# Projecting x unnormalised in a gated cross-attention block

## Chip, cores and metric

One core of a Trainium2 chip. The metric is the device time of one execution in microseconds (us), lower is better; the median of the runs shown is used.

## What is computed

32 sequences of 128 tokens with 128 features. A block of cross-attention with 16 heads of 64, then a feed-forward block, each added to x behind a gate. Everything is fp32.

```python
def _layernorm(x, axis=-1, eps=1e-05):
    m = jnp.mean(x, axis=axis, keepdims=True)
    v = jnp.var(x, axis=axis, keepdims=True)
    return (x - m) / jnp.sqrt(v + eps)

# cross-attention, q = layernorm(x), k = v = ctx
qh = split_heads(q @ Wq)
kh = split_heads(k @ Wk)
vh = split_heads(v @ Wv)
dots = jnp.einsum('bhid,bhjd->bhij', qh, kh) * SCALE
dots = jnp.where(mask[:, None, None, :], mask_value, dots)
dots = jnp.where(causal[None, None, :, :], mask_value, dots)
attn = jax.nn.softmax(dots, axis=-1)
out = jnp.einsum('bhij,bhjd->bhid', attn, vh)
out = out.transpose(0, 2, 1, 3).reshape(b, n, h * d)
return out @ Wo + bo

# feed-forward: two linear layers, weights rounded to 8 bits, plus 2 * B(A x)
h = qat_lora_linear(hidden_states, W_fc, b_fc, A_fc, B_fc)
h = jax.nn.gelu(h, approximate=False)
h = qat_lora_linear(h, W_proj, b_proj, A_proj, B_proj)

x = x + jnp.tanh(g_xattn[0]) * xattn(_layernorm(x), ctx, ctx, ..., mask)
x = x + jnp.tanh(g_ffn[0]) * ffn(_layernorm(x), ...)
```

## The kernel before

Each engine has its own instruction stream, written out by hand, with semaphores between them. The unit of work is a batch (one sequence), and each engine runs a function `slot(i, c)` for batch 4i+c: batches 0 and 1 are written out (`LEAD`), batches 2 to 13 come from a loop of three turns with four slots (`BODY`), the rest is written out again, with fillers between the steps that prepare the feed-forward weights (`quantise`, `turn_range`, `turn_max`) and begin the feed-forward (`group_stats`, `turn_x`, `ups`).

TensorE (PE), one slot (L875): the scores of batch b (L822, 32 products into the four banks A0 to A3); two of four groups of transposes of the softmax of batch b-1 (`turn_probs`, L837); the output projection of batch b-2 (L867); the other two groups; six jobs, four of them Q and K features of the next pair of batches (`project_qk`, L779), two of them V of this batch (`project_v`, L787); and attention times V of batch b-1 (`attend`, L855). Projections are made from fp32 values split into a high and a low part (`tT_hi`, `tT_lo` for x and ctx, `Wq_hi`, `Wq_lo` and so on), three products each (L768 to L770).

x and ctx go through in pairs of batches. ctx arrives already transposed (`CT`) and POOL splits it (`ctx_split`, L239: a copy, then a subtraction, 128x256 each). x arrives by rows in `X`. For each pair DVE takes mean and variance (`pair_stats`, L458), POOL raises to -0.5 (`pair_rstd`, L221), DVE normalises into `xn` (`pair_norm`, L472), PE transposes twice at the end of odd slots (`turn`, L772, into bank A2, after the copy of v out of it), ACT copies the high part (`turn_hi`, L354) and DVE subtracts (`turn_lo`, L484). POOL also adds the gated bias to X (`pair_resid`).

Softmax: DVE adds the mask bias to the scores and takes the minimum per row in one custom operation for each head (`mask_max`, L508, the instruction at L517), with the constant 1.0 as its factor; ACT exponentiates (`exps`, L363); DVE inverts the sums (`inverse`, L522); POOL multiplies (`normalise`, L233). In a slot, `inverse(.., 3)` of batch b-1 stands on DVE behind the first eight heads of batch b, and `normalise(.., 3)` of batch b-1 is the first thing on POOL, behind the `ctx_split` of the slot before. ACT copies groups 0 and 2 of the transposed softmax and the projected Q and K (`qk_copy`, L358), DVE groups 1 and 3, the head outputs and V (`v_copy`, L490).

The start: DMAs are issued from two queues, SP's (L173 to L195) and ACT's (L338 to L343), in the order of the lines. PE warms up on `ident` (L922), computes the two LoRA products B(A) (`lora_ba`, L927), transposes pair 0, projects K and Q of pair 0, one bank per feature (`FIRST_BANKS`), and computes the scores of batch 0 in two halves (L965, L972), V of batch 0 (L975), then `slot(0, 0)` and `slot(0, 1)`. ACT makes the high parts of the weights, DVE and POOL the low parts. ACT copies features 0, 2, 4 and 6 of pair 0 and all of the first half of pair 1.

Of the kernel before, what the change touches and what calls it, by code (L numbers as in the profile page):

```python
# [20 lines left out]
BIG = 2.0 ** 127  # L21
# [35 lines left out]
def build(nc, x, ctx, mask, g_xattn, g_ffn, Wq, Wk, Wv, Wo, bo, W_fc, b_fc, W_proj, b_proj, lora, out):  # L57
    st = ExitStack()
    with st:
# [3 lines left out]
        def sem(name):  # L63
# [22 lines left out]
        power = sb("power", [P, 4])  # L86
        Wq_hi = sb("Wq_hi", [P, INNER], F32R)
# [14 lines left out]
        factors = sb("factors", [RANK, 2 * (P + FF)])  # L102
        Wl = sb("Wl", [P, 2, FF])
# [13 lines left out]
        xn2 = (xn[:, :].rearrange("p a t -> p (a t)"), CT[:, 0:4 * P])  # L117
# [3 lines left out]
            for n in ("A0", "A1", "A2", "A3", "T0", "T1", "O0", "O1"))  # L121
# [3 lines left out]
        FIRST_TURN, TURN_1, FIRST_V = A0, T1, (T0, O0)  # L125
        LORA = (A1, A3)
        TURN_X = (O1, O1, O1, O0, O1, O0, O1, O0)

        (ld_wq0, ld_wq1, ld_wk0, ld_wk1, ld_x0, ld_x1, ld_x2, ld_c0, ld_c1, ld_c2, ld_mask0, ld_mask, ld_wv0,
         ld_wv1, ld_wo, ld_bias, ld_gate, ld_ffn, ld_bfc, ld_lora) = (sem(n) for n in (  # L130
             "ld_wq0", "ld_wq1", "ld_wk0", "ld_wk1", "ld_x0", "ld_x1", "ld_x2", "ld_c0", "ld_c1", "ld_c2",
             "ld_mask0", "ld_mask", "ld_wv0", "ld_wv1", "ld_wo", "ld_bias", "ld_gate", "ld_ffn",
             "ld_bfc", "ld_lora"))

        (ident_set, consts_set, w_hi, wq_lo, wk_lo0, wk_lo1, wv_hi, wv_lo, gates_ready, wo_ready,
         gbias_ready, lora_done, lora_out, wprep, wmax_turned, w1_hi_ready,
         w12_ready) = (sem(n) for n in (
             "ident_set", "consts_set", "w_hi", "wq_lo", "wk_lo0", "wk_lo1", "wv_hi", "wv_lo",
             "gates_ready", "wo_ready", "gbias_ready", "lora_done", "lora_out",
# [31 lines left out]
        def _(sp):  # L171
            maskb_v = mask.rearrange("(a b) j -> a (b j)", a=1)
            sp.dma_start(CT[:, 0:2 * P], ctx[:, 0:2 * P]).then_inc(ld_c0, 16)  # L173
            sp.dma_start(Wk_raw[:, 0:HALF], Wk[:, 0:HALF]).then_inc(ld_wk0, 16)
            sp.dma_start(Wk_raw[:, HALF:], Wk[:, HALF:]).then_inc(ld_wk1, 16)
            sp.dma_start(maskb[:, 0:4 * P], maskb_v[:, 0:4 * P].to_broadcast([P, 4 * P]))\
                .then_inc(ld_mask0, 16)
            sp.dma_start(Wv_raw[:, 0:HALF], Wv[:, 0:HALF]).then_inc(ld_wv0, 16)
            sp.dma_start(CT[:, 2 * P:4 * P], ctx[:, 2 * P:4 * P]).then_inc(ld_c1, 16)
# [15 lines left out]
            sp.dma_start(bfc[:, :], b_fc).then_inc(ld_bfc, 16)  # L195
# [13 lines left out]
        def _(pool):  # L209
            pool.memset(ident[:, :], 0.0).then_inc(ident_set, 1)  # L210
            pool.memset(causal[:, :], 0.0).then_inc(consts_set, 1)
            pool.memset(power[:, :], -0.5).then_inc(consts_set, 1)
# [14 lines left out]
            def pair_resid(i, c):  # L227
                pool.wait_ge(ln_done, 2 * i + c + 1)
# [865 lines left out]
```

## Time and profile before

| | us |
|---|---|
| median of 3 runs | 453.32 |
| lowest, highest | 453.2, 453.56 |
| the profiled execution's own time | 453.68 |
| its span in the trace | 451.9 |
| PE busy | 442.4 (98%) |
| DVE busy | 342.3 (76%) |
| ACT busy | 330.1 (73%) |
| POOL busy | 198.8 (44%) |

The span runs from the first to the last instruction. Busy times are sums of instruction records; on PE a record includes the pipeline, so records of neighbours overlap and the distance between two starts is what an instruction costs. "Idle before" is how long an engine stood still ahead of an instruction, with what released it.

### The profile page before, as it was taken

How to read it: one execution, taken by the hardware profiler on the slowest of the kernel's cores; microseconds unless marked ns; L12 is line 12 of the kernel's file. 1: busy time of each engine (PE TensorE's matmuls, PEld its weight loads, DVE VectorE, ACT ScalarE, POOL GpSimd, SP SyncE). 2: the span in 40 equal slices, each digit the busy share in tenths (PEclk: the TensorE clock that was granted, in tenths of full speed). 3: DMA queues.
4: the chain of work that ended last, by engine and by line, in shares of the span. 5: the costliest groups of instructions: out<-in, count | busy, mean ns of one | idle time of the engine just before them, and what ended most of it. 6: DMA issues, size and time to landing. Idle time of an engine off the chain costs nothing.

```text
span 451.9 us, 13485 instructions
## 1 busy us (share of the span) xinstructions
PE 442.4 (98%) x4472; PEld 409.1 (91%) x4472; DVE 342.3 (76%) x1681; ACT 330.1 (73%) x1280; POOL 198.8 (44%) x221
## 2 busy tenths in 40 slices
PE   6989999999999999999999999999999999999997
PEld 5879999999999999999999999999999998899897
DVE  3878878878787878788878787878879889745541
ACT  4698777777777778888877777877777778645531
POOL 2465454435453535353544444464545445413420
PEclk9899999999999999999999999999999999999999
DMA  6910000000000000000000000000000000001101
GB/s 212 396 65 2 1 4 1 1 0 0 0 0 0 0 0 1 2 1 2 2 2 1 3 1 2 2 1 2 1 3 2 2 2 2 1 0 48 43 30 71
DMA packets 4548, 10.31 MB, mean 23 GB/s; under 512 B 896, under 2 KB 1920, under 8 KB 4240
## 3 DMA queue, kind: packets, MB, share of 16 engines
q1 hardware_dynamic: 3744, 8.39, 4.9%
q10 hardware_dynamic: 752, 1.26, 0.8%
q8 instruction: 28, 0.46, 0.4%
q14 instruction: 24, 0.20, 0.1%
HBM read 7.56 MB, written 2.10 MB: 21 GB/s over the span
## 4 chain that ended last, share of the span: by engine, by line
PE 93%; DVE 2%; DMA 2%; issue 1%; POOL 1%; ACTq 0%; ACT 0%; POOLq 0%; DVEq 0%
PE A L822 13%; PE O L855 13%; PE T L837 13%; PE O L867 12%; PE A L768 11%; PE A L770 11%; PE A L769 11%; PE T L1028 6%; DMA prob<-in_L_xattn_Wq 2%; DVE prob L517 1%; POOL prob L236 1%; PE A L776 1%; PE O L997 1%; DVE v L492 1%; PE O L918 0%
## 5 line engine op out<-in xcount | busy, mean ns | idle before, releaser
L236 POOL TENSOR_TENSOR prob<-prob,invsum 128x512 f32<-128x512 f32 x128 | 134.7, 1056 | 191.6 <-DVE invsum L525 191.6
L366 ACT ACTIVATE prob<-prob,rowmin 128x128 f32<-128x128 f32 x512 | 198.4, 396 | 0.0
L517 DVE CUSTOM_DVE_ANT_0 prob<-A,bias 128x128 f32<-128x128 f32 x512 | 113.1, 286 | 17.8 <-PE A L822 17.2
L366 ACT ACTIVATION_READ_ACCUMULATOR prob<-prob,rowmin 128x1 f32 x512 | 100.2, 196 | 0.0
L375 ACT ACTIVATE probT<-T 128x512 f32<-128x512 f32 x64 | 37.7, 589 | 78.1 <-PE T L837 78.0
L837 PE MATMUL T<-ident,prob 128*128 128x128 f32 x512 | 68.8, 276 | 1.1 <-POOL prob L236 1.0
L822 PE MATMUL A<-qk 64*128 64x128 f32 x1024 | 66.0, 278 | 1.4 <-ACT qk L360 0.7
L822 PEld LDWEIGHTS A<-qk 64*128 64x128 f32 x1024 | 59.7, 188 | 7.0 <-issue 5.1
L360 ACT ACTIVATE qk<-A 128x512 f32<-128x512 f32 x120 | 64.3, 586 | 1.0 <-PE A L770 0.6
L855 PEld LDWEIGHTS O<-probT,v 128*64 128x64 f32 x1024 | 55.2, 137 | 9.6 <-issue 8.9
L855 PE MATMUL O<-probT,v 128*64 128x128 f32 x1024 | 63.2, 276 | 0.4 <-DVE tT_lo L712 0.4
L867 PE MATMUL O<-Wo_sb,headT 128*128 128x128 f32 x512 | 62.9, 275 | 0.0
L837 PEld LDWEIGHTS T<-ident,prob 128*128 128x128 f32 x512 | 56.4, 141 | 5.7 <-POOL prob L236 1.8
L492 DVE COPY v<-A 128x512 f32<-128x512 f32 x62 | 42.5, 686 | 24.9 <-PE A L770 23.9
L867 PEld LDWEIGHTS O<-Wo_sb,headT 128*128 128x128 f32 x512 | 60.0, 192 | 0.1
L538 DVE COPY headT<-O 128x512 f32<-128x512 f32 x64 | 43.8, 690 | 11.0 <-PE O L855 9.9
L531 DVE COPY probT<-T 128x512 f32<-128x512 f32 x64 | 43.6, 681 | 2.3 <-PE T L837 2.3
L517 DVE DVE_READ_ACCUMULATOR2_ANT rowmin<- 128x1 f32 x512 | 42.6, 83 | 0.0
L443 ACT ACTIVATE v<-A,bfc 128x512 f32<-128x512 f32 x32 | 21.7, 689 | 22.3 <-PE A L770 22.1
L768 PE MATMUL A<-tT_hi,Wq_hi 128*128 128x256 f32 x120 | 35.9, 300 | 0.0
L768 PE MATMUL A<-tT_hi,Wk_hi 128*128 128x256 f32 x120 | 33.4, 279 | 0.0
L769 PE MATMUL A<-tT_lo,Wq_hi 128*128 128x256 f32 x120 | 33.4, 278 | 0.0
(163 smaller groups left out, 735.9 us busy)
## 6 DMA issues: line engine op xcount, KB each, us to landing
CT<-in_ctx SPq DMA_DIRECT2D x1, 1792.0 KB, 11.5
out<-X SPq DMA_DIRECT2D x7, 256.0 KB, 2.0
X<-in_x SPq DMA_DIRECT2D x1, 1664.0 KB, 15.5
prob<-in_L_xattn_Wk SPq DMA_DIRECT2D x2, 256.0 KB, 4.8
prob<-in_L_xattn_Wq ACTq DMA_DIRECT2D x2, 256.0 KB, 7.8
Wo_sb<-in_L_xattn_Wo SPq DMA_DIRECT2D x1, 512.0 KB, 12.1
maskb<-in_mask_BxS_bf SPq DMA_DIRECT2D x1, 448.0 KB, 15.9
CT<-in_ctx SPq DMA_DIRECT2D x2, 128.0 KB, 5.5
```

Of the source, the lines that this page charges most:

```text
L236: pool.tensor_tensor(pr, pr, invsum[:, c % 2, 4 * g:4 * g + 4].unsqueeze(2) .to_broadcast([P, 4, P]), ALU.mult).then_inc(prob_done, 1)
L360: act.activation(qk[:, c % 2, j], bank[:, :].rearrange("p (a t) -> p a t", a=2), ACT.Copy).then_inc(qk_out, 1)
L366: e = act.activation(prob[:, c % 2, h, :], prob[:, c % 2, h, :], ACT.Exp, bias=rowmin[:, c % 2, h:h + 1], scale=-1.0, accum_out=rowsum[:, ...
L492: dve.tensor_copy(v[:, c % 2, w // 2, 512 * (w % 2):512 * (w % 2) + 512], bank[:, :])\
L517: m = dve.tensor_tensor_reduce(prob[:, c % 2, h, :], A[g][:, n * P:n * P + P], bias[:, c % 2, :], 1.0, FMAX, ALU.add, ALU.min, rowmin[:, c ...
L768: pe.matmul(dst, w_hi, m_hi, start=True, stop=False)
L769: pe.matmul(dst, w_hi, m_lo, start=False, stop=False)
L770: return pe.matmul(dst, w_lo, m_hi, start=False, stop=True)
L822: m = pe.matmul(A[2 * (j // 4) + e][:, j % 4 * P:j % 4 * P + P], qk[rows, par, j, 0, q], qk[rows, par, j, 1, q], start=True, stop=True)
L837: t = pe.transpose(T[g % 2][:, n * P:n * P + P], prob[:, c % 2, 4 * g + n, :], ident[:, :])
L855: m = pe.matmul(O[j // 4][DH * e:DH * e + DH, j % 4 * P:j % 4 * P + P], v[:, par, r, col:col + DH], probT[:, place(j, e), :], start=True, ...
L867: m = pe.matmul(O0[:, 0:P], headT[:, j * P:j * P + P], Wo_sb[:, j, :], start=(j == 0), stop=(j == FEATS - 1))
```

## The change

x is no longer normalised before the projection. The query of a row is (x - mean) Wq / std. The mean is taken out of the weights: `centre` is a matrix of -SCALE on the diagonal plus SCALE/128 everywhere, and `centre_wq` multiplies it into Wq on PE, two products of 128x512. 1/std goes into `mask_max` as a column of factors in place of the constant 1.0. `BIG`, the mask's bias, becomes 2^118.

The host hands over `xc`, x and ctx of each pair side by side, both transposed, beside x by rows; so x is loaded twice (2.1 MB more). POOL's `split` now covers both (128x512). `xn`, `turn`, `turn_hi`, `pair_norm` and `turn_lo` are gone from the loop, and pair statistics and the bias on X are made one pair ahead instead of two.

The start is reordered: Wq first on both queues, then x and ctx of pair 0 and Wk; Q before K on PE; POOL splits Wv before pair 1; of the four first copies of pair 1 DVE makes two (`second_copy`), ACT two (`second_copies`). The gates and the bias on X are made inside `slot(0, 1)`. In slot 1 ACT's copies stand ahead of exponentials.

The LoRA factors come in four transfers late on SP's queue instead of one early on ACT's, their products are made in the slots of batches 24 and 25, in bank O1, and DVE adds them from there. `weight_1_hi` moves from batch 22 to 26, `weight_1_lo` from 23 to 27, `weight_2` from 26 to 28. The statistics of the feed-forward have tiles of their own.

```diff
-            sp.dma_start(CT[:, 0:2 * P], ctx[:, 0:2 * P]).then_inc(ld_c0, 16)
-            sp.dma_start(Wk_raw[:, 0:HALF], Wk[:, 0:HALF]).then_inc(ld_wk0, 16)
+            sp.dma_start(Wq_raw[:, 0:HALF], Wq[:, 0:HALF]).then_inc(ld_wq0, 16)
+            sp.dma_start(XC[:, 0:4 * P], xc[:, 0:4 * P]).then_inc(ld_xc0, 16)
             sp.dma_start(Wk_raw[:, HALF:], Wk[:, HALF:]).then_inc(ld_wk1, 16)
+            sp.dma_start(Wv_raw[:, 0:HALF], Wv[:, 0:HALF]).then_inc(ld_wv0, 16)
...
-            sp.dma_start(CT[:, 4 * P:], ctx[:, 4 * P:]).then_inc(ld_c2, 16)
+            sp.dma_start(XC[:, 8 * P:16 * P], xc[:, 8 * P:16 * P]).then_inc(ld_xc2, 16)
             sp.dma_start(Wo_sb[:, :, :], Wo.rearrange("p (q d) -> p q d", d=P)).then_inc(ld_wo, 16)
-            sp.dma_start(X[:, 6 * P:], x[:, 6 * P:]).then_inc(ld_x2, 16)
+            sp.dma_start(X[:, 6 * P:], x[:, 6 * P:]).then_inc(ld_x1, 16)
+            sp.dma_start(XC[:, 16 * P:], xc[:, 16 * P:]).then_inc(ld_xc3, 16)
             sp.dma_start(maskb[:, 4 * P:], ...)
...
-            act.dma_start(X[:, 0:2 * P], x[:, 0:2 * P]).then_inc(ld_x0, 16)
-            act.dma_start(factors[:, :], lora).then_inc(ld_lora, 16)
-            act.dma_start(Wq_raw[:, 0:HALF], Wq[:, 0:HALF]).then_inc(ld_wq0, 16)
             act.dma_start(Wq_raw[:, HALF:], Wq[:, HALF:]).then_inc(ld_wq1, 16)
-            act.dma_start(X[:, 2 * P:6 * P], x[:, 2 * P:6 * P]).then_inc(ld_x1, 16)
+            act.dma_start(Wk_raw[:, 0:HALF], Wk[:, 0:HALF]).then_inc(ld_wk0, 16)
+            act.dma_start(X[:, 0:6 * P], x[:, 0:6 * P]).then_inc(ld_x0, 16)
             act.dma_start(Wv_raw[:, HALF:], Wv[:, HALF:]).then_inc(ld_wv1, 16)
...
-                keys, of = (slice(None), c % 2, slice(2 * P, 4 * P)), bass.ds((4 * i + 2 * c) * P, 2 * P)
-                pool.tensor_copy(tT_hi[keys], CT[:, of]).then_inc(ctx_hi, 1)
+                of = bass.ds((2 * i + c) * (4 * P), 4 * P)
+                pool.tensor_copy(tT_hi[:, c % 2], XC[:, of]).then_inc(t_hi, 1)
...
+            wk_split()
             pair_rstd(0, 0)
-            wk_split()
-            pair_rstd(0, 1)
-            pool.wait_ge(ln_done, 2)
-            pool.wait_ge(ld_c1, 16)
-            ctx_split(0, 1)
             wv_split(0)
             wv_split(1)
+            pool.wait_ge(ld_xc1, 16)
+            split(0, 1)
             slot(0, 0)
...
+            def second_copies():
+                for j in range(2):
+                    act.wait_ge(qk_done, FEATS + j + 1)
+                    act.activation(qk[:, 1, j], A[j][:, :].rearrange("p (a t) -> p a t", a=2),
+                                   ACT.Copy).then_inc(qk_out, 2)
...
                     m = dve.tensor_tensor_reduce(prob[:, c % 2, h, :], A[g][:, n * P:n * P + P],
-                                                 bias[:, c % 2, :], 1.0, FMAX, ALU.add, ALU.min,
+                                                 bias[:, c % 2, :], rstd[:, k:k + 1], FMAX, ALU.add, ALU.min,
                                                  rowmin[:, c % 2, h:h + 1])
...
+            def first_slot():
+                mask_max(0, 0, 1)
+                mask_max(0, 0, 2)
+                mask_max(0, 0, 3)
+                batch_bias(0, 1)
+                inverse(0, 0, 0)
+                inverse(0, 0, 1)
+                second_copy(2)
+                second_copy(3)
+                values_copy(0, 0, 0)
+                values_copy(0, 0, 1)
+                inverse(0, 0, 2)
...
+            def add_lora(n):
+                dve.wait_ge(wprep, 12)
+                dve.wait_ge(lora_ready, n + 1)
+                dve.scalar_tensor_tensor(out=Wt[:, n, :], in0=O1[:, :], scalar=LORA_SCALE,
+                                         in1=Wt[:, n, :], op0=ALU.mult, op1=ALU.add)\
+                    .then_inc(wprep, 1)
...
-                if c % 2 == 1 and pair_there(i, c, 2):
-                    pe.wait_ge(v_out, 2 * (4 * i + c) + 1)
-                    turn(i, c // 2 + 2, A2)
...
             pe.wait_ge(ident_set, 2)
-            warm(6)
-            pe.wait_ge(ld_lora, 16)
-            for n in range(2):
-                lora_ba(n)
-            pe.wait_ge(ln_done, 1)
-            first_turn(FIRST_TURN)
+            warm(8)
+            pe.wait_ge(consts_set, 5)
+            centre_wq(0)
+            centre_wq(1)
+            pe.wait_ge(t0_lo, 1)
             pe.wait_ge(w_hi, 1)
             for j in range(4):
-                first_project(Wk_hi, Wk_lo, j, 2 * P, range(2))
+                first_project(Wq_hi, Wq_lo, j, 0, range(2))
+            pe.wait_ge(wq_lo, 1)
+            for j in range(4):
+                first_project(Wq_hi, Wq_lo, j, 0, range(2, 3))
+            pe.wait_ge(w_hi, 2)
             pe.wait_ge(wk_lo0, 1)
             for j in range(4):
-                first_project(Wk_hi, Wk_lo, j, 2 * P, range(2, 3))
...
+                first_project(Wk_hi, Wk_lo, j, 2 * P).then_inc(qk_done, 1)
...
-            fillers = {16: turn_range, 17: turn_max, 31: lambda: turn_x(0), 32: lambda: turn_x(1)}
+            fillers = {16: turn_range, 17: turn_max, 24: lambda: lora_ba(0), 25: lambda: lora_ba(1),
+                       31: lambda: turn_x(0), 32: lambda: turn_x(1)}
```

## Rows read from the trace of the kernel before

**Rows 1.** The page: busy times, the chain that ended last, one costly group
```profile
PE 442.4 (98%) x4472; PEld 409.1 (91%) x4472; DVE 342.3 (76%) x1681; ACT 330.1 (73%) x1280; POOL 198.8 (44%) x221
...
PE 93%; DVE 2%; DMA 2%; issue 1%; POOL 1%; ACTq 0%; ACT 0%; POOLq 0%; DVEq 0%
...
L517 DVE CUSTOM_DVE_ANT_0 prob<-A,bias 128x128 f32<-128x128 f32 x512 | 113.1, 286 | 17.8 <-PE A L822 17.2
```

**Rows 2.** Groups of PE instructions: count | busy us, mean ns | idle before
```profile
L776 PE MATMUL A<-ident,xn 128*128 128x128 f32 x28 | 5.4, 274 | 0.0
```

**Rows 3.** Timeline of PE, 60 to 120 us: start us, us, instruction; scores only
```profile
60.19 2.06 PE L822 MATMUL A<-qk 64*128 64x128 f32 x32
...
71.90 2.06 PE L822 MATMUL A<-qk 64*128 64x128 f32 x32
...
83.82 2.06 PE L822 MATMUL A<-qk 64*128 64x128 f32 x32
...
95.56 2.06 PE L822 MATMUL A<-qk 64*128 64x128 f32 x32
...
107.52 2.06 PE L822 MATMUL A<-qk 64*128 64x128 f32 x32
```

**Rows 4.** Timeline of PE, the start
```profile
4.51 1.12 PE L929 MATMUL A<-factors 16*128 16x512 f32 x2
...
5.48 1.05 PE L932 MATMUL A<-factors 16*128 16x128 f32 x8
...
10.62 0.36 PE L918 MATMUL O<-tT_hi,Wq_hi 128*128 128x256 f32 x1 [2.34 <-DVE Wq_lo L596]
...
15.15 1.16 PE L822 MATMUL A<-qk 64*128 64x128 f32 x16
...
18.76 1.16 PE L822 MATMUL A<-qk 64*128 64x128 f32 x16 [0.67 <-DVE qk L607]
...
21.34 0.28 PE L768 MATMUL A<-tT_hi,Wq_hi 128*128 128x256 f32 x1
...
25.02 2.06 PE L822 MATMUL A<-qk 64*128 64x128 f32 x32 [0.69 <-ACT qk L360]
...
36.50 2.06 PE L822 MATMUL A<-qk 64*128 64x128 f32 x32
```

**Rows 5.** Timeline of ACT, DVE and POOL, the start
```profile
9.12 0.63 ACT L348 ACTIVATE Wq_hi<-prob 128x512 fp32r<-128x512 f32 x1 [1.80 <-DMA prob<-in_L_xattn_Wq]
...
9.78 0.69 DVE L596 SCALAR_TENSOR_TENSOR Wq_lo<-prob,Wq_hi 128x512 fp32r<-128x512 f32 x1 [2.00 <-ACT Wq_hi L348]
...
10.34 1.28 POOL L265 TENSOR_TENSOR Wk_lo<-prob,Wk_hi 128x512 fp32r<-128x512 f32 x1 [5.07 <-ACT Wk_hi L348]
```

**Rows 6.** Groups of DVE instructions: count | busy us, mean ns | idle before
```profile
L665 DVE TENSOR_SCALAR Wt<-Wf,wscale 128x512 f32<-128x512 f32 x2 | 0.9, 456 | 0.0
...
L667 DVE TENSOR_SCALAR Wt<-Wt 128x512 f32<-128x512 f32 x2 | 0.8, 395 | 0.0
```

**Rows 7.** Timeline of POOL and PE, at the start of batch 6
```profile
83.86 0.73 POOL L247 TENSOR_TENSOR tT_lo<-CT,tT_hi 128x256 fp32r<-128x256 f32 x1 [0.19 <-POOL tT_hi L244]
...
87.22 1.04 POOL L236 TENSOR_TENSOR prob<-prob,invsum 128x512 f32<-128x512 f32 x1 [2.63 <-DVE invsum L525]
...
88.53 1.04 PE L837 MATMUL T<-ident,prob 128*128 128x128 f32 x8
```

**Rows 8.** DMA issues: KB each, median us to landing; and one issue's time
```profile
prob<-in_L_xattn_Wk SPq DMA_DIRECT2D x2, 256.0 KB, 4.8
...
maskb<-in_mask_BxS_bf SPq DMA_DIRECT2D x1, 448.0 KB, 15.9
...
9.05 0.77 SPq L191 DMA_DIRECT2D maskb<-in_mask_BxS_bf  x1
```

**Rows 9.** Stretches: busy by engine, granted clock, DMA share, GB/s
```profile
12.00:13.00 1.00, 1.00 (x7) 1.00 (x7) 0.96 (x5) 1.00 (x3) 0.46 (x1) 0.50 0.75 303
...
16.00:18.00 2.00, 2.00 (x20) 1.73 (x17) 1.52 (x10) 0.97 (x2) 2.00 (x3) 1.00 1.05 442
```

More of the change, by code:

```diff
@@ L392, in slot @@
                     probT_copy(i, c - 1, 2)
+                second = isinstance(i, int) and 4 * i + c == 1
+                if second:
+                    jobs(i, c, (0, 1))
+                    probT_copy(i, c - 1, 2)
                 if there(i, c):
                     exps(i, c, 1)
-                if there(i, c - 1) and pair_there(i, c, 1):
+                if there(i, c - 1) and pair_there(i, c, 1) and not second:
                     probT_copy(i, c - 1, 2)
@@ L551, in slot @@
                 if there(i, c):
-                    if not first:
-                        mask_max(i, c, 0)
+                    mask_max(i, c, 0)
                     mask_max(i, c, 1)
-                    if first:
-                        turn_lo(0, 1, TURN_1)
                 if there(i, c - 1):
                     inverse(i, c - 1, 3)
+                if second:
+                    pair_stats(0, 1)
                 if there(i, c - 1):
@@ L575, in slot @@
                     add_y(i, c - 2)
-                soon = first or not pair_there(i, c, 1)
+                soon = not pair_there(i, c, 1)
                 if there(i, c):
@@ L809, in scores @@
                 r, par = c % 2, c // 2 % 2
-                if half[0] == 0 and not (isinstance(i, int) and 4 * i + c == 0):
+                if half[0] == 0 and isinstance(i, int) and 4 * i + c == 1:
+                    pe.wait_ge(qk_out, FEATS + 4)
+                elif half[0] == 0 and not (isinstance(i, int) and 4 * i + c == 0):
                     if pair_there(i, c - 1, 1):
@@ L870, in project @@
                     m.then_inc(y_done, 1)
-            filler_read = {16: (wprep, 3), 17: (wprep, 5), 31: (f_lo, 1), 32: (f_lo, 2)}
+            filler_read = {16: (wprep, 3), 17: (wprep, 5), 24: (wprep, 13), 25: (wprep, 14),
+                           31: (f_lo, 1), 32: (f_lo, 2)}
             def slot(i, c, filler=None):
                 jobs = pair_there(i, c, 1)
-                if there(i, c) and not (isinstance(i, int) and 4 * i + c == 0):
+                if isinstance(i, int) and 4 * i + c == 1:
+                    scores(0, 1, range(4))
+                    pe.wait_ge(qk1_dve, 2)
+                    scores(0, 1, range(4, FEATS))
+                elif there(i, c) and not (isinstance(i, int) and 4 * i + c == 0):
                     scores(i, c)
@@ L972, in _ @@
             scores(0, 0, range(4, FEATS))
-            for n in range(2):
-                pe.wait_ge(wv_lo, n + 1)
-                project_v(0, 0, n, FIRST_V[n])
+            pe.wait_ge(wv_lo, 2)
+            project_v(0, 0, 1, FIRST_V[1])
             for c in range(LEAD):
@@ L980, in _, with lora_ba @@
                     slot(i, c)
+            def lora_ba(n):
+                pe.wait_ge(ld_lora, 80)
+                if n == 0:
+                    m = pe.matmul(O1[:, :], Afc[:, :], BfcT[:, :], start=True, stop=True)
+                else:
+                    for c in range(CHUNKS):
+                        m = pe.matmul(O1[:, c * P:c * P + P], Apr[:, c * P:c * P + P], BprT[:, :],
+                                      start=True, stop=True)
+                m.then_inc(lora_ready, 1)
             def turn_range():
```

292 lines of the change are left out of this document (126 added, 166 removed).

## The prediction

> **What bounds the kernel now.** I read the page first: TensorE (PE) is busy for 98% of the span, VectorE (DVE) for 76%, ScalarE (ACT) for 73%, GpSimd (POOL) for 44%, and the chain that ended last lies on PE for 93% of the span [rows 1]. So outside the ends of the kernel only PE work counts. The timeline of PE says the same at close range: one batch is one slot of PE work, and from one slot's scores (L822) to the next nothing waits. A slot in which two transposes of xn are issued (L776, odd batches) lasts 11.92 and 11.96 us (71.90 to 83.82, 95.56 to 107.52), one without them 11.71 and 11.74 us [rows 2, 3]. The start is different. The scores of batch 0 begin only at 15.15 us, batch 1 at 25.02, batch 2 at 36.50 [rows 4], where a PE that never waited would have come far sooner: here DMA landings, copies and splits decide. I therefore count the steady slots by PE's work and the start by chains.
>
> **1. Turning x in the loop (removed).** Per pair, two 128x128 transposes leave PE, one 256-wide copy leaves ACT, and two normalisations and one 256-wide subtraction leave DVE. There are 28 such transposes, 14 pairs [rows 2]. PE pays (11.92 + 11.96 - 11.71 - 11.74)/2 = 0.22 us a pair (not the 0.27 us of a record, since records overlap) [rows 3]. One pair falls into batch 1, which I count with the start; 13 x 0.22 = **2.8 us saved**. What leaves ACT and DVE lay beside PE and saves nothing.
>
> **2. LoRA products (moved).** The two products used to fill PE's wait for data in the start. They now stand in the slots of batches 24 and 25, on the path. The first took 5.48 - 4.51 = 0.97 us, the second 1.05 us by its row [rows 4]: **2.0 us added**. DVE's `add_lora` (one 512-wide operation, about 0.69 us [rows 5]) takes the place of two quantising steps of similar length. Behind it stand inverse and the copy of v, which the next scores await; the steps around it move with PE's slot, so I cost it at nothing. Without that cover it would cost up to 0.7 us twice.
>
> **3. 1/std in the masking (an unseen cost).** The 512 masking operations keep their form, but the scalar becomes a column in SBUF instead of a constant. The trace has no such pair for this operation. The nearest is a 512-wide tensor_scalar: 395 ns with two constants (L667), 456 ns with one column and one constant (L665) [rows 6]. So between 0 and 61 ns each; below nothing is excluded, since the operands only grow. I take 0, because the operation already streams two tensors and pays 0.22 us per head (113.1/512) [rows 1], and keep 61 ns for the range. In a steady slot even that is hidden: eight heads are masked before the inverse that releases `normalise(.., 3)`, 8 x 0.061 = 0.49 us, while that normalise ended at 88.26 and PE's use of it, the second half of the group of eight turns begun at 88.53, comes at about 88.97, 0.7 us later [rows 7]. In the start, where DVE is on the chain, it costs about 1 us.
>
> **4. The split on POOL (wider).** It now covers x and ctx: 512 wide instead of 256. The subtraction goes from 0.73 us to 1.28 us [rows 5, 7]; with some 0.25 us for the wider copy the split ends 0.8 us later, at about 85.4 instead of 84.59. Behind it is queued `normalise(.., 3)` at 87.22, which waited 2.63 us for DVE [rows 7]. **0**, except in batch 27, where `weight_1_lo` (1.28 us) is moved behind a split: I put **0.1 us** there. The split waits for the last V product of the pair as before.
>
> **5. The start, by chain.** What held it before was mainly Wq: it landed at 9.12 (ACT waited 1.80 us for it), then copy, split, and PE went on at 10.62 [rows 4, 5]. Now Wq's two halves are first on both queues. Wk's halves, second and third on their queue and each of the same 256 KB, landed 4.8 us after issue in the middle [rows 8]. For a block that is first on its queue I take 3.4 us, a landing at 4.1, and with two such blocks at a time 6.0 for the block of x and ctx and 8.0 for Wk's second half. Then:
> PE warms up until about 5.0; two centring products (128x512 fp32, 0.97 us each as the LoRA product of that shape) end at 6.95; they wait for nothing and cost nothing, since x and ctx aren't split before then. DVE's two 512-wide steps on x and ctx end at 7.3. PE starts projecting at 7.3 with Wq (8 products, 0.12 us each), needs Wq_lo at 8.0 and Wk_lo at 8.7, and ends the first four features at 10.2. ACT reaches Wk's second half at 8.6, POOL's split of it (1.28 us) ends at 9.9, so PE goes on to 11.7 without a gap. **Scores of batch 0: 11.7 instead of 15.15.** This includes that PE no longer idles for 2.34 us before 10.62 [rows 4], after which its clock was granted at 0.50 from 12 to 13 us, the lower of its two levels (1.2 GHz), against 1.00 from 16 on [rows 9].
> DVE masks four heads (0.9 us) and copies features 5 and 7 (0.7 each), to 15.0: second scores at 15.0 instead of 18.76. POOL: Wk_lo, 1/std at 12.8, two splits of Wv to 15.3, the split of pair 1 (2.1 us) to 17.4: jobs of batch 0 at 17.4 instead of 21.34, 2.8 us long. Of their four copies two are now DVE's, so the scores of batch 1 begin at 20.3 instead of 25.02 [rows 4]. In batch 1 the turns wait as before for inverse and normalise (some 0.9 us of waits in all), and the last copy of v stands on DVE behind the inverse of a group of exponentials that ACT ends only at 31.0: scores of batch 2 at 31.9 instead of 36.50. **Saved: 4.6 us.** Bounds: 2.5 us, if the x and ctx block lands 1 us later and the columns of part 3 cost 1 us; 6 us, if every landing is 1 us sooner and the waits in batch 1 vanish.
>
> **The sum.** -2.8 + 2.0 + 0.1 - 4.6 = -5.3 us. The profiled execution took 453.68 us around a span of 451.9; the median is 453.32. The span should come to 446.6 and the median to **448.0 us**. What is late next is the same as now: PE, in every slot.
>
> **Rivals.**
> (a) The data are late. The order of the queues changes, but x is loaded twice, and the block of x and ctx might land at 9.1, as Wq did. Then projection starts at 10.4 instead of 7.3 and 3.1 us of the 4.6 are lost: 453.32 - 1.5 - 2.8 + 2.1 = 451.1 us. For it: Wq's slow landing before, when other transfers shared the engines. Against: it is second in its queue, and everything needed before it is four blocks long.
> (b) The second copy of x holds up the rest of the mask. Some 2.1 MB more are queued ahead of it. Before, it landed at 25.0 (issued 9.05, 15.9 us [rows 8]). At the 442 GB/s that the engines moved from 16 to 18 us [rows 9] they take 4.75 us: 29.7, and DVE asks for it before batch 2, at 31.8. If it lands at 34, the stall is 2.2 us: 450.2 us. My chance from these rows is 1 in 20.
> The Trainium skill, "DMA: Bandwidth & Descriptors", section "Where 436 GB/s comes from", says that a transfer from HBM is held to about 358 GB/s per core. By that page the copy would take an estimated 5.9 us, the mask would land at 30.9, and I would give the stall 1 chance in 8. The rows of this trace are above that rate, so I keep to them.
> (c) Slower: the masking operation with a column scalar loses more than the nearest row shows. It decides from the point where eight of them use up 0.7 us, 90 ns each. At 150 ns each, normalise comes 0.5 us late in each of 29 slots: +14.5 us, and with the 2 us of the start 453.3 - 5.3 + 16.5 = about 464 us. For it: every head of every batch passes through it; against it: 61 ns in the nearest rows.
> (d) The turns were cover. The transposes go, but PE waits as long for the copy of v or for ACT: 453.32 + 2.1 - 4.6 = 450.8 us. Against it: slots without turns, with the same copies, run at 11.7 us and show no wait.
>
> **How the numbers follow.** Forecast, with its own bounds 446.0 to 449.8: 0.66. (a) 0.14, (b) 0.05, (c) 0.07, (d) 0.05; 0.03 for a start that gains nothing and LoRA on top, about the time of before. The range from 445.8 to 451.2 holds the forecast and (a), (b), (d) for the most part. About 0.2% (0.9 us) is what a measurement of this kernel can tell from no change. Faster by more than that: 0.66 + 0.14 + 0.05 + 0.05 less a little for the upper ends, 0.87; within it 0.05; slower 0.08.
>
> **What the changed profile would show.** Slots of odd batches at 11.7 us like the even ones, no L776 group; two slots at 24 and 25 near 12.7 us; masking still near 0.22 us per head; POOL idle before normalise(.., 3) in steady slots about 0.8 us shorter and PE still without waits; first scores at 11.7, batch 2 at 31.9 us; no stretch at the lower clock after 7 us. I am wrong if batch 2 starts after 34, if DVE waits for the mask, or if PE waits for L236 in every slot.

## The result, and the profile after

| | before | after |
|---|---|---|
| median, same chip | 453.41 us (453.2 to 453.56) | **455.98 us** (455.38 to 456.19) |
| ratio, 95% interval | | 1.0055 [1.0037, 1.0072] |
| profiled execution, its span | 453.68, 451.9 us | 455.38, 453.4 us |

The changed kernel is 0.55% slower, 455.98 us; 448.0 us was forecast, and the time lies outside the range of 445.8 to 451.2. From the page of the changed kernel: the busy times, the chain that ended last, and the masking group, the counterparts of [rows 1].

```profile
PE 444.5 (98%) x4448; PEld 407.1 (90%) x4448; DVE 349.0 (77%) x1635; ACT 325.0 (72%) x1260; POOL 209.2 (46%) x223
...
PE 89%; DVE 6%; POOL 2%; DMA 1%; issue 1%; ACT 0%; SPq 0%; DVEq 0%; ACTq 0%; POOLq 0%
...
L518 DVE CUSTOM_DVE_ANT_0 prob<-A,bias,rstd 128x128 f32<-128x128 f32 x512 | 144.0, 348 | 19.1 <-PE A L825 18.2
```

PE has 24 instruction records fewer (32 of turns gone, 28 in the loop and four in the start; four of the centring and four of the longer warm-up added, as each of these fp32 products leaves two records), and yet 2.1 us more busy time. DVE's share of the chain went from 2% to 6%. The masking operation went from 286 to 348 ns. All three will be needed.

Next, PE's timeline of the changed kernel, scores only (start us, us, instruction), the counterpart of [rows 3, 4]. The first two lines are the halves of batch 0, then come batches 1, 2, 3 and 4, then 24, 25, 26, 28 and 29.

```profile
11.58 1.16 PE L825 MATMUL A<-qk 64*128 64x128 f32 x16
...
15.55 1.16 PE L825 MATMUL A<-qk 64*128 64x128 f32 x16 [0.48 <-DVE qk L621]
...
20.41 2.06 PE L825 MATMUL A<-qk 64*128 64x128 f32 x32
...
33.45 2.06 PE L825 MATMUL A<-qk 64*128 64x128 f32 x32 [0.42 <-DVE v L491]
...
45.27 2.06 PE L825 MATMUL A<-qk 64*128 64x128 f32 x32
...
57.09 2.06 PE L825 MATMUL A<-qk 64*128 64x128 f32 x32
...
294.11 2.06 PE L825 MATMUL A<-qk 64*128 64x128 f32 x32
...
307.13 2.06 PE L825 MATMUL A<-qk 64*128 64x128 f32 x32
...
320.18 2.06 PE L825 MATMUL A<-qk 64*128 64x128 f32 x32
...
343.82 2.06 PE L825 MATMUL A<-qk 64*128 64x128 f32 x32
...
356.43 2.06 PE L825 MATMUL A<-qk 64*128 64x128 f32 x32 [0.30 <-DVE v L491]
```

Cut at the starts of scores, the two spans compare like this; the lengths are differences of start times in the two traces:

| stretch | before | after | measured | forecast |
|---|---|---|---|---|
| to the scores of batch 2 | 36.50 | 33.45 | -3.05 | -4.6 |
| batches 2 to 23 | 260.69 | 260.66 | -0.03 | -2.4 |
| batches 24, 25 (LoRA) | 23.70 | 26.07 | +2.37 | +1.8 |
| batches 26, 27 | 23.63 | 23.63 | 0.0 | -0.1 |
| batch 28 | 11.73 | 12.61 | +0.88 | 0 |
| batches 29, 30 | 20.88 | 21.54 | +0.66 | 0 |
| from batch 31 to the end | 74.77 | 75.43 | +0.66 | 0 |
| span | 451.9 | 453.4 | +1.50 | -5.3 |

The loss has no single place: every row is worse than forecast, by 6.8 us in all. The row to look at is the second. The turns are gone, and odd slots are now as long as even ones, but **both are 11.82 us long** (45.27 to 57.09), where slots without turns used to take 11.71 to 11.74 [rows 3]. The 22 slots give back by 0.1 us each what the turns had freed, and PE waits for nothing in them.

### The profile page after: what moved, and what is told of

Read it like the earlier page. It is cut to its first block, busy times and chain, and to the rows that moved or that the text cites. A ratio compares the mean times of both kernels' runs of the same rounds, so it can differ in the third digit from the quotient of the medians.

```text
span 453.4 us, 13327 instructions
## 1 busy us (share of the span) xinstructions
PE 444.5 (98%) x4448; PEld 407.1 (90%) x4448; DVE 349.0 (77%) x1635; ACT 325.0 (72%) x1260; POOL 209.2 (46%) x223
## 4 chain that ended last, share of the span: by engine, by line
PE 89%; DVE 6%; POOL 2%; DMA 1%; issue 1%; ACT 0%; SPq 0%; DVEq 0%; ACTq 0%; POOLq 0%
PE A L825 13%; PE T L840 12%; PE O L858 12%; PE O L870 12%; PE A L779 11%; PE A L781 11%; PE A L780 10%; PE T L1031 6%; DVE prob L518 2%; DMA prob<-in_L_xattn_Wk 1%; DVE v L491 1%; POOL prob L249 1%; PE O L1000 1%; DVE xn L713 0%; ACT prob L373 0%
## 5 line engine op out<-in xcount | busy, mean ns | idle before, releaser
L518 DVE CUSTOM_DVE_ANT_0 prob<-A,bias,rstd 128x128 f32<-128x128 f32 x512 | 144.0, 348 | 19.1 <-PE A L825 18.2
L373 ACT ACTIVATION_READ_ACCUMULATOR prob<-prob,rowmin 128x1 f32 x512 | 98.7, 193 | 0.0
L858 PEld LDWEIGHTS O<-probT,v 128*64 128x64 f32 x1024 | 55.2, 137 | 12.4 <-issue 11.7
L367 ACT ACTIVATE qk<-A 128x512 f32<-128x512 f32 x116 | 62.7, 585 | 3.3 <-PE A L781 2.6
L781 PE MATMUL A<-tT_hi,Wk_lo 128*128 128x256 f32 x120 | 34.0, 283 | 0.0
## 6 DMA issues: line engine op xcount, KB each, us to landing
maskb<-in_mask_BxS_bf SPq DMA_DIRECT2D x1, 448.0 KB, 20.0
```

Source lines behind the costliest of these rows:

```text
L367: act.activation(qk[:, c % 2, j], bank[:, :].rearrange("p (a t) -> p a t", a=2), ACT.Copy).then_inc(qk_out, 1)
L373: e = act.activation(prob[:, c % 2, h, :], prob[:, c % 2, h, :], ACT.Exp, bias=rowmin[:, c % 2, h:h + 1], scale=-1.0, accum_out=rowsum[:, ...
L518: m = dve.tensor_tensor_reduce(prob[:, c % 2, h, :], A[g][:, n * P:n * P + P], bias[:, c % 2, :], rstd[:, k:k + 1], FMAX, ALU.add, ALU.min ...
L781: return pe.matmul(dst, w_lo, m_hi, start=False, stop=True)
L858: m = pe.matmul(O[j // 4][DH * e:DH * e + DH, j % 4 * P:j % 4 * P + P], v[:, par, r, col:col + DH], probT[:, place(j, e), :], start=True, ...
```

## The experiments

Each ratio is to the kernel before, timed on the same chip in the same sitting. The changed kernel stands at 1.0055; 0.1% is 0.45 us.

**A constant in place of the 1/std column.** The changed kernel, with 1.0 for the column in the masking operation, so that its scores are not divided by the standard deviation.

```diff
-  bias[:, c % 2, :], rstd[:, k:k + 1], FMAX, ALU.add, ALU.min,
+  bias[:, c % 2, :], 1.0, FMAX, ALU.add, ALU.min,
```

> The changed kernel with the constant 1.0 back in the masking operation instead of the column of 1/std; so the queries are not divided by the standard deviation, everything else is as changed. Theory A (the column is what holds the changed kernel up): the masking operation goes from 348 back to 286 ns, batch 2 starts at about 32.2 instead of 33.45 us, the waits for normalise in batches 30 and 31 (0.55 and 0.72 us) vanish, and the median falls by 2.5 to 3.5 us, to about 453. If the longer spacing of the 256-wide products also comes from the columns, the slots fall from 11.82 to 11.72 us and it falls by another 2.2 us, to about 451. Theory B (the column is hidden beside PE; order and the LoRA products do it): under 0.5 us.

453.64 us, 0.9999 [0.999, 1.0009]: 0.56%, about 2.5 us, better than the changed kernel. The page's masking group, then the scores of batch 2:

```profile
L518 DVE CUSTOM_DVE_ANT_0 prob<-A,bias 128x128 f32<-128x128 f32 x512 | 112.9, 285 | 18.9 <-PE A L825 18.1
```

```profile
32.40 2.06 PE L825 MATMUL A<-qk 64*128 64x128 f32 x32 [0.41 <-DVE v L491]
```

The column costs 348 - 285 = 63 ns per head. But the steady slots stay at 11.82 us: the 2.5 us come from the start (batch 2 begins 1.05 us sooner), from one slot (batch 19, 12.05 to 11.82), from batch 30 (9.73 to 9.24) and from the end (75.43 to 74.7). So the column is a cause, and the 0.1 us per slot is another.

**The column alone, in the kernel before.** The same operation, reading a column of ones.

```diff
+  ones = sb("ones", [P, 1])
...
+  pool.memset(ones[:, :], 1.0).then_inc(consts_set, 1)
...
-  bias[:, c % 2, :], 1.0, FMAX, ALU.add, ALU.min,
+  bias[:, c % 2, :], ones[:, 0:1], FMAX, ALU.add, ALU.min,
```

> The kernel before with the masking operation's factor read from a column of ones in place of the constant 1.0, same results. Theory A: the operation goes to 348 ns; in the steady slots it is hidden (slots stay at 11.72 and 11.94 us) unless it is what spaces the 256-wide products; the start and the last slots lengthen by about 1 us each: 455 to 456 us. If it spaces the products, another 2.5 us. Theory B: under 0.5 us, 453.5 us.

455.7 us, 1.004 [1.0027, 1.0053]: 2.0 us by the medians. Its masking group on the page:

```profile
L519 DVE CUSTOM_DVE_ANT_0 prob<-A,bias,ones 128x128 f32<-128x128 f32 x512 | 144.0, 347 | 16.8 <-PE A L824 16.3
```

First scores and scores of batch 2 on its timeline:

```profile
15.65 1.16 PE L824 MATMUL A<-qk 64*128 64x128 f32 x16
...
37.51 2.06 PE L824 MATMUL A<-qk 64*128 64x128 f32 x32
```

The cost lies at the two ends again: batch 30 takes 9.62 instead of 9.14, the end 75.4 instead of 74.8. Batch 2 begins at 37.51 instead of 36.50, but only half of that belongs to the column. The first scores, ahead of every masking operation, already came at 15.65 instead of 15.15; in the other traces of this start they lie anywhere from 14.02 to 15.09. From the first scores to batch 2 it is 21.86 instead of 21.35 us: 0.5 us for the column. Its steady slots remain 11.70 to 11.76 and 11.92 to 11.96 us. The two medians put the column at 2.0 us in the kernel before and 2.5 us in the changed one, nearly all of it where DVE or the work behind it has no slack, and nothing in a steady slot.

**The layout alone, in the kernel before.** With the column acquitted of the steady slots, what differs there? Not the products' number, shape or order. The tiles have moved, though: x and ctx in one tile for all pairs (XC), `centre`, two more statistics tiles ahead of the weights. Two unused tiles move those of the kernel before: one of 16,896 bytes per partition ahead of tT_hi, and one ahead of Wq_hi that moves what follows by 64 bytes.

```diff
+  pad = sb("pad", [P, 4224])
...
   tT_hi = sb("tT_hi", [P, 2, 4 * P], F32R)
...
+  pad_1 = sb("pad_1", [P, 12])
   Wq_hi = sb("Wq_hi", [P, INNER], F32R)
```

> The kernel before with two unused tiles (16.9 KB and 48 bytes per partition), so that the projection's operands lie at the same addresses in SBUF as in the changed kernel. If addresses cause the longer spacing of the 256-wide products (24 to a slot, 4 ns each), the slots lengthen by 0.1 us and the median by about 2.8 us, to 456. If they don't, no change, 453.4 us.

456.12 us, 1.0057 [1.004, 1.0074]: two tiles that nothing reads cost as much as the whole change. Slots are 11.82 and 12.03 us instead of 11.72 and 11.94 on average. This is the second cause, and it needed no part of the change.

**The change without its LoRA products.** Products and `add_lora` left out, so the LoRA term is missing from the FFN weights.

```diff
-            fillers = {16: turn_range, 17: turn_max, 24: lambda: lora_ba(0), 25: lambda: lora_ba(1),
-                       31: lambda: turn_x(0), 32: lambda: turn_x(1)}
+            fillers = {16: turn_range, 17: turn_max, 31: lambda: turn_x(0), 32: lambda: turn_x(1)}
...
-  add_lora(b - 24)
+  dve.sem_inc(wprep, 1)
```

> The changed kernel without the two LoRA products and their addition (2*B(A x) is left out of both linear layers). The slots of batches 24 and 25 go from 13.02 and 13.05 back to 11.82 us: 453.6 us, 2.4 us less. If the products only filled time in which PE would have waited, the fall is under 0.5 us; by their durations in the kernel before (0.97 and 1.05 us) it would be 2.0 us.

453.83 us, 1.0002 [0.9993, 1.0012], 0.53% or 2.4 us less than with them. PE's timeline, scores of batches 24 to 27:

```profile
294.25 2.06 PE L825 MATMUL A<-qk 64*128 64x128 f32 x32
...
306.07 2.06 PE L825 MATMUL A<-qk 64*128 64x128 f32 x32
...
317.89 2.06 PE L825 MATMUL A<-qk 64*128 64x128 f32 x32
...
329.71 2.06 PE L825 MATMUL A<-qk 64*128 64x128 f32 x32
```

The slots of 13.02 and 13.05 us are 11.82 without the products: 1.20 and 1.23 us each, where 0.97 and 1.05 had been taken from the start. PE waits for nothing in the two slots of the changed kernel, so `add_lora`, which this run leaves out as well, has no visible part in that.

**Which of the two shifts.** The pads of the layout run, one at a time.

> The kernel before with one unused tile of 16,896 bytes per partition ahead of tT_hi; all later tiles move by that, so the weights keep their place within each 128 bytes. If the distance from the start of SBUF (which bank or section the operands fall into) is what spaces the products, slots are 11.82 and 12.04 us and the median 456; if only the weights' place within small units counts, 11.72 and 11.94 us, 453.5.

> The kernel before with an unused tile of 48 bytes per partition behind power; only the weights and what follows move, by 64 bytes after rounding. If the weights' place within small units counts, slots are 11.82 and 12.04 us, median 456; if the large shift counts, 11.72 and 11.94 us, 453.5. Exactly one of this kernel and the one with the large shift should be slow, unless each carries a part.

The large one alone: 453.48 us, 1.0 [0.999, 1.0011]. The small one alone, in two executions: **456.37 us, 1.0064 [1.0044, 1.0084]**. So 64 bytes decide, and 16,896 don't. Groups of PE instructions by line and tile (count | busy us, mean ns | idle before), the projections with Wk (Wq's go into the same group) and with Wv. First the large shift:

```profile
L769 PE MATMUL A<-tT_hi,Wk_hi 128*128 128x256 f32 x120 | 33.4, 279 | 0.0
...
L769 PE MATMUL A<-Wv_hi,tT_hi 128*128 128x512 f32 x62 | 24.6, 396 | 0.0
```

then the small one:

```profile
L769 PE MATMUL A<-tT_hi,Wk_hi 128*128 128x256 f32 x120 | 33.9, 282 | 0.0
...
L769 PE MATMUL A<-Wv_hi,tT_hi 128*128 128x512 f32 x62 | 24.6, 396 | 0.0
```

Only the 256-column products, whose weights come from the Wq and Wk tiles while tT streams, got longer, by some 3 ns each in the mean; the 512-column products, in which Wv streams and tT is loaded as the weights, did not. A slot has 24 of the first kind, and its 0.1 us is 4 ns for each. The distances between starts, averaged over the timelines from 60 to 250 us, bear that out. One such product begins 119.2 to 119.5 ns after another in the kernel before and in the layouts as fast as it, and 122.4 to 122.8 ns in the slow ones. The step from the last of a group to the product on Wv grows from some 114 to 123 ns. The scores, the output projection and attention times V keep their lengths within 0.02 us. Scores of batches 3 to 6 with the large shift,

```profile
48.21 2.06 PE L823 MATMUL A<-qk 64*128 64x128 f32 x32
...
60.17 2.06 PE L823 MATMUL A<-qk 64*128 64x128 f32 x32
...
71.87 2.06 PE L823 MATMUL A<-qk 64*128 64x128 f32 x32
...
83.80 2.06 PE L823 MATMUL A<-qk 64*128 64x128 f32 x32
```

and with the small one:

```profile
48.34 2.06 PE L823 MATMUL A<-qk 64*128 64x128 f32 x32
...
60.38 2.06 PE L823 MATMUL A<-qk 64*128 64x128 f32 x32
...
72.20 2.06 PE L823 MATMUL A<-qk 64*128 64x128 f32 x32
...
84.23 2.06 PE L823 MATMUL A<-qk 64*128 64x128 f32 x32
```

**Where the two tiles lie within 128 bytes.** In the kernel before, tT_hi starts at byte 57,472 of each partition and Wq_hi at 144,064: 0 and 64 past a multiple of 128. In the changed kernel they are at 74,368 and 161,024, both 0 past. No trace shows these bytes; the distances of 86,592 and 86,656 between the two tiles follow from the sizes of the tiles in between. Two readings were left: weights at 0 are bad, or weights at the same place as tT are bad. A 64-byte pad ahead of tT_hi alone gives (64, 0); with the small pad (`pad_1`) as well, in the second run, it gives (64, 64).

```diff
+  pad = sb("pad", [P, 16])
...
   tT_hi = sb("tT_hi", [P, 2, 4 * P], F32R)
...
+  pad_1 = sb("pad_1", [P, 12])
   Wq_hi = sb("Wq_hi", [P, INNER], F32R)
```

> The kernel before with an unused tile of 64 bytes per partition ahead of tT_hi. tT and the weights both move by 64: tT_hi starts at 64 within 128 bytes and Wq_hi at 0 (before: 0 and 64, with the small shift: 0 and 0). If the two operands must not lie at the same place within 128 bytes (a conflict between them), the slots stay at 11.72 and 11.94 us, 453.5. If the weights' own place counts (0 is slow, 64 is fast), 11.82 and 12.04, 456.

> The kernel before with 64 bytes ahead of tT_hi and 48 more (64 after rounding) ahead of the weights: both tT_hi and Wq_hi start at 64 within 128 bytes. Conflict between the two: slow, 11.82 and 12.04 us, 456. The weights' own place: fast, 453.5.

453.64 us, 1.0007 [0.9994, 1.002], and, in two executions, 456.3 us, 1.007 [1.0048, 1.0092]. The whole table, with slots without and with turns:

| tT, weights within 128 bytes | kernel | slot, us | ratio |
|---|---|---|---|
| 0, 64 | before | 11.71 to 11.74, 11.92 to 11.96 | 1 |
| 0, 64 | large shift | 11.71 to 11.76, 11.93 to 11.96 | 1.0 |
| 64, 0 | both shifted | 11.74, 11.96 | 1.0007 |
| 0, 0 | small shift | 11.82, 12.03 | 1.0064 |
| 0, 0 | layout | 11.82, 12.03 | 1.0057 |
| 64, 64 | same place | 11.82, 12.02 | 1.007 |

It is the relative place that counts: the same place is slow, 64 bytes apart isn't. No distance between 0 and 64 was tried. The pads move every tile behind them too, so by the pads alone it is shown for the weights against the group of tiles around tT; that the longer products are the ones that read both points at these two. Why they are longer is not shown. That the two reads of PE get in each other's way is a guess. The Trainium skill, "SBUF — State Buffer", section "Who interferes with whom", gives PE two read ports that are independent, one for the moving operand and one for loading weights. By that rule the length of a product should not depend on where the two tiles lie. The measured slots differ by 0.1 us in three layouts against three, so here the measurement decides.

**The changed kernel at places 0 and 64.** 3,584 bytes ahead of tT, and the two statistics tiles behind the weights.

```diff
+  pad = sb("pad", [P, 896])
...
-  f_meanvar = sb("f_meanvar", [P, 4, 2])
-  f_rstds = sb("f_rstds", [P, 4])
...
+  f_meanvar = sb("f_meanvar", [P, 4, 2])
+  f_rstds = sb("f_rstds", [P, 4])
```

> The changed kernel with a pad of 3,584 bytes ahead of tT_hi and the two new statistics tiles moved behind the weights: tT_hi and Wq_hi have the place within 4 KB that they have in the kernel before. If that place counts, the slots fall from 11.82 to 11.72 us and the median by 2.5 to 3 us, to 453.2. If the position in SBUF as a whole counts (the large shift), no change, 456.

452.99 us, 0.999 [0.998, 1.0]: 0.65%, 2.9 us, back from the changed kernel without touching an instruction, and from there the change is at par with the kernel before. Scores of batches 3 to 5 on its timeline:

```profile
45.09 2.06 PE L826 MATMUL A<-qk 64*128 64x128 f32 x32
...
56.83 2.06 PE L826 MATMUL A<-qk 64*128 64x128 f32 x32
...
68.57 2.06 PE L826 MATMUL A<-qk 64*128 64x128 f32 x32
```

11.74 us per slot, later 11.71. With this the turns' 0.22 us a pair are really saved.

**Batch 28.** Its slot of 12.61 us came from DVE. The changed kernel's DVE timeline in the slot:

```profile
352.13 0.69 DVE L491 COPY v<-A 128x512 f32<-128x512 f32 x1 [0.72 <-PE A L781]
352.74 0.17 DVE L526 RECIPROCAL invsum<-rowsum 128x4 f32<-128x4 f32 x1
352.83 1.81 DVE L713 TENSOR_SCALAR xn<-X,f_meanvar,f_rstds 128x128 f32<-128x128 f32 x4
354.56 0.47 DVE L478 BATCH_NORM_STATS2 stats<-X 128x6 f32<-128x128 f32 x2
...
355.62 0.66 DVE L491 COPY v<-A 128x512 f32<-128x512 f32 x1
```

The first normalisation of the FFN (1.81 us) stood here before, too. New behind it are the statistics of the last pair, which the column form needs one pair later than the old one: 0.47 us and small ones, ahead of the v copy that the scores of batch 29 await. This run puts them into slot 26.

```diff
-  if c % 2 == 0 and pair_there(i, c, 1):
+  if c % 2 == 0 and pair_there(i, c, 1) and not (i is LOOPS and c == 16):
...
+  if i is LOOPS and c == 14:
+      pair_stats(i, 9)
```

> The changed kernel with the statistics of the last pair made in the slot of batch 26 instead of 28. My theory: in slot 28 they stand on DVE behind group_norm(0) (1.81 us) and ahead of the inverse and the copy of v that PE waits for; the slot falls from 12.61 to about 12.0 us (what is left is weight_1_lo on POOL, ahead of normalise), 455.4 us. Rival: POOL's weight_1_lo and 1/std, moved behind the split of batch 27, are the whole of it: no change.

455.75 us, 1.0052 [1.0035, 1.0069]. By the ratio that can't be told from the changed kernel; in the trace the slot went from 12.61 to 12.26, still 0.44 over the others. A part of what remained can be seen in the changed kernel. Its POOL timeline:

```profile
346.01 1.28 POOL L327 TENSOR_TENSOR W_lo<-Wt,W_hi 128x512 fp32r<-128x512 f32 x1
347.24 1.02 POOL L316 TENSOR_TENSOR f_rstds<-f_meanvar,power 128x4 f32<-128x4 f32 x1
348.23 1.04 POOL L249 TENSOR_TENSOR prob<-prob,invsum 128x512 f32<-128x512 f32 x1
```

and its PE timeline:

```profile
349.33 0.65 PE L840 MATMUL T<-ident,prob 128*128 128x128 f32 x4 [0.21 <-POOL prob L249]
```

PE waits 0.21 us for the last of the three, and `weight_1_lo` (L327) stands ahead of it; the 1/std of the feed-forward (L316) stood here before, too. The wait was the same with the statistics moved. That is the collision of part 4, a slot later than I had put it.

**LoRA in the wait of batch 1.** To the kernel with places 0 and 64: the factors as one transfer, last on ACT's queue, the two products in slot 1, where PE waits for DVE in any case, copies on ACT, and the weights' preparation back in its old slots.

```diff
-            fillers = {26: weight_1_hi, 31: lambda: turned_hi(0), 32: lambda: turned_hi(1)}
+            fillers = {22: weight_1_hi, 31: lambda: turned_hi(0), 32: lambda: turned_hi(1)}
...
+                second = isinstance(i, int) and 4 * i + c == 1
...
+                if second:
+                    lora_ba(0)
...
+                if second:
+                    lora_ba(1)
...
-            fillers = {16: turn_range, 17: turn_max, 24: lambda: lora_ba(0), 25: lambda: lora_ba(1),
-                       31: lambda: turn_x(0), 32: lambda: turn_x(1)}
+            fillers = {16: turn_range, 17: turn_max, 31: lambda: turn_x(0), 32: lambda: turn_x(1)}
```

> The changed kernel with the addresses of the pad of 3,584 bytes (452.99 us), and the LoRA products made in the slot of batch 1, where PE waits for the masking: the factors come in one transfer last on ACT's queue, ACT copies the products there, and the weights' preparation has its places of before (batches 18 to 26). If the waits of slot 1 cover the products, slots 24 and 25 return to 11.72 us, slot 1 stays at about 13.1, and slot 28 loses the part of weight_1_lo: 450.4 us. If the products push the chain of slot 1, it grows by up to 2.0 us and 452.4 is left.

450.62 us, 0.9934 [0.9911, 0.9956]: 2.5 us gained over the kernel it was made from. Slots 24 and 25 are 11.71 and 11.70, slot 1 grew from 13.00 to 13.27, and with `weight_1_lo` gone from POOL slot 28 fell to 12.14.

**All of it.** That, with the last pair's statistics in slot 26 and, in batch 1, the last copy of v ahead of the third group's inverse on DVE.

```diff
-  if c % 2 == 0 and pair_there(i, c, 1):
+  if c % 2 == 0 and pair_there(i, c, 1) and not (i is LOOPS and c == 16):
...
+  if i is LOOPS and c == 14:
+      pair_stats(i, 9)
+  if second:
+      values_copy(i, c, 1)
...
-  if there(i, c) and not soon:
+  if there(i, c) and not soon and not second:
```

> The same, and in addition the statistics of the last pair in slot 26, and in slot 1 the last copy of v ahead of the inverse of the third group (PE's next scores wait for the copy only). Slot 28 from about 12.2 to 11.8 us, slot 1 0.4 us shorter: 449.7 us. If DVE's work is only pushed to another wait, as for the e11 kernel, 450.4.

**449.24 us, 0.9916 [0.9899, 0.9932]**, 0.84% below the kernel before. Its PE timeline: scores of batch 1, the LoRA products, scores of batches 2 and 3.

```profile
20.32 2.06 PE L827 MATMUL A<-qk 64*128 64x128 f32 x32
...
23.33 1.12 PE L883 MATMUL O<-factors 16*128 16x512 f32 x2
...
27.14 1.15 PE L887 MATMUL O<-factors 16*128 16x128 f32 x8
...
33.07 2.06 PE L827 MATMUL A<-qk 64*128 64x128 f32 x32
...
44.77 2.06 PE L827 MATMUL A<-qk 64*128 64x128 f32 x32
```

Slot 28 is 11.70 us, slot 1 is 12.75 with both products in it, 0.52 less than with the copy of v behind the inverse.

## Why the prediction was wrong

The forecast sum was -5.3 us of span; it came to +1.5. (The bounds of the start, 2.5 and 6 us, would give 446.6 to 450.1 us in this sum, where the forecast says 446.0 to 449.8; nothing here hangs on it.) The 6.8 us between them, by the runs:

| cause | price, us | from |
|---|---|---|
| products 3 to 4 ns longer by their tiles' places | 2.9, or 2.5 | ratios, or the two spans, 453.4 - 450.9; places 0 and 64 against the change |
| column: start 1.05, batch 19 0.23, batch 30 and end 1.2 | 2.5 | constant against the change |
| batch 28 | 0.8 | 12.61 - 11.82 |
| LoRA, 2.4 instead of 2.0 | 0.4 | without the products |
| start beyond the column | 0.5 | 1.55 - 1.05 |

They add to 7.1 with the ratios' 2.9, as ratios of whole executions and pieces of single traces don't close exactly, and to 6.7 with the spans' 2.5.

**What failed outright: an assumption that was never written as a term.** Part 1 counted the turns as pure gain, and the slots of odd batches were to be "at 11.7 us like the even ones". Nothing in the working asked whether the products that stay keep their length. The diff moved the tiles they read; no part and no rival priced that. It cost 2.5 to 2.9 us, about as much as removing the turns had brought (13 x 0.22). The turns' price itself was right: 0.20 to 0.21 us with the tiles at places 0 and 0 or 64 and 64, 0.22 otherwise.

**Part 3, the column: the wrong end of the bound.** Bounds of 0 and 61 ns, and I took 0, arguing that the operation streams two tensors already. It measured 62 ns (348 - 286). The nearest row, 456 against 395 ns [rows 6], had it to 1 ns; the argument against that row rested on no row. The second half of the step held: a steady slot hides it, as the slack of 0.7 us against 0.49 said. "In the start, where DVE is on the chain, it costs about 1 us" held in the changed kernel, with 1.05; in the kernel before it was 0.5. But the sum took nothing for it, though the step said so. Never counted were the last slots and the tail, where DVE and the engines behind it are on the chain: 9.62 instead of 9.14 us in batch 30 and 0.65 us after it, in the run with the column alone. Rival (c) had the right operation but the wrong place, since 62 ns are below its 90 ns and the steady slots never paid.

**Part 2, LoRA: mis-sized.** 2.43 us of slots instead of 2.0. The durations were of products in the start; in a full slot they took 1.20 and 1.23. From the product's start to the next it is still 1.05 and 1.09 us there, so the rest lies in the steps around it. That `add_lora` costs nothing held: PE shows no wait in either slot.

**Part 4: hidden in steady slots as said, but it missed what moved to batch 28.** I put 0.1 us on batch 27. There PE lost nothing; in batch 28 `weight_1_lo` held POOL and the last pair's statistics held DVE, together 0.8 us. With the statistics moved the slot fell by 0.35 us (12.61 to 12.26), with `weight_1_lo` back in its old slot and the LoRA products in slot 1 by 0.48 (12.62 to 12.14, at the places 0 and 64); with both moves it is 11.70. The statistics' move by one pair stood in the diff, and I did not follow the last of them into the slot where it meets the FFN's work.

**Part 5, the start: the chain held up to batch 1, then lost 1.5 us.** Forecast, then measured: first scores 11.7, 11.58; second 15.0, 15.55; batch 1 20.3, 20.41; batch 2 31.9, 33.45. On the way some errors cancelled: PE began to project at 6.71 instead of 7.3, then waited for the second half of Wk_lo; and the second scores' delay was made up by batch 1. The last step took 13.04 us instead of 11.6. These PE lines of the changed kernel in slot 1 show why:

```profile
26.67 0.63 PE L840 MATMUL T<-ident,prob 128*128 128x128 f32 x4 [0.57 <-DVE probT L532]
...
27.66 0.50 PE L779 MATMUL A<-Wv_hi,tT_hi 128*128 128x512 f32 x1 [0.36 <-DVE rowmin L518]
```

PE waits for DVE, whose queue now carries masking operations 62 ns longer each, and at the end for the copy of v. Its DVE timeline there, and a line of ACT's:

```profile
32.64 0.18 DVE L526 RECIPROCAL invsum<-rowsum 128x4 f32<-128x4 f32 x1 [1.75 <-ACT prob L373]
32.74 0.66 DVE L491 COPY v<-A 128x512 f32<-128x512 f32 x1
```

```profile
29.77 1.31 ACT L367 ACTIVATE qk<-A 128x512 f32<-128x512 f32 x2 [1.46 <-PE A L781]
```

The inverse waited 1.75 us for ACT and held the ready copy behind it. This was the right last link, but ACT ended at 32.6 and not at 31.0. The change itself has a hand in that: it put ACT's copies ahead of exponentials in slot 1, so ACT stood still for 1.46 us until PE's late products came, copied, and only then took the exponentials that the inverse awaits. With the constant that wait is 0.59 us and the slot 12.08, so about 0.5 us were misjudged apart from the column. Putting the copy of v ahead of the inverse won 0.52 us in the last run.

**Rivals (a), (b), (d).** (a) No: first scores were on time. (b) No: the second copy of x did delay the mask, but the mask landed early enough. From the changed kernel: the mask's row among the DMA issues, its line on SP's timeline, and the stretch from 20 to 25 us (busy by engine, granted clock, DMA share, GB/s):

```profile
maskb<-in_mask_BxS_bf SPq DMA_DIRECT2D x1, 448.0 KB, 20.0
```

```profile
9.12 1.20 SPq L197 DMA_DIRECT2D maskb<-in_mask_BxS_bf  x1
```

```profile
20.00:25.00 5.00, 4.77 (x52) 4.07 (x52) 4.97 (x24) 4.71 (x24) 2.70 (x4) 1.00 1.09 459
```

9.12 + 20.0 = 29.1 us, forecast 29.7, and DVE did not wait for it. The Trainium skill's rate in "DMA: Bandwidth & Descriptors", "Where 436 GB/s comes from", of about 358 GB/s, would have given 30.9; the transfers here moved 459 GB/s. (d) No: with the tiles at good places the slots are at 11.71 to 11.74 us. The clock stayed at its upper level: granted at 1.00 from 12 to 13 us and in the mean of the span, against 0.50 from 12 to 13 us before [rows 9]. Of the signs of a right forecast, masking "near 0.22 us per head" failed at once: 144.0/512 is 0.28. None of the three signs for "wrong" came (batch 2 before 34, no wait for the mask, no wait for L236 in steady slots), and the time was wrong all the same: they watched waits, and the largest loss was no wait.

## What to carry to other kernels

When a change adds or resizes tiles in a kernel that one engine bounds to 98%, write down where the tiles lie that this engine reads, before and after, and time a version with the old relative places; here two unused tiles alone made the kernel before as slow as the changed one. Where a cost is unseen and the nearest row gives a number, take the number: an argument for a better value needs a row too. Follow every moved step into the first and the last slots, where nothing hides it.

## What the runs showed of the hardware that was unexpected

TensorE's 256-column products took some 3 to 4 ns longer each (0.1 us a slot, 0.6 to 0.7% of the kernel) when the weight tile and the moving tile began at the same place within 128 bytes, and not when they were 64 bytes apart; the 512-column products with Wv, at the same places, stayed at 396 ns. A per-partition column in place of a constant cost VectorE 62 ns per 128x128 masking operation (348 against 286) and 61 ns in a 512-wide tensor_scalar (456 against 395). In these two operations the price did not grow with the width.
